# A recommender block on one core: logit rows in another order, and a prologue dealt out anew among the engines

## The chip, the core and the metric

One core of a Trainium2 chip. TensorE multiplies matrices and transposes, VectorE and ScalarE take its results out of PSUM and do the elementwise work, GpSimd does elementwise work on SBUF, SyncE issues most DMAs. The engines run side by side, each through its own instructions in order, and wait for each other on semaphores. The metric is the device time of one launch in microseconds; lower is better.

## The reference

Everything is float32. B = 512 queries, S = 50 history items each, D = 256 features, H = 4 heads of 64, A = 64 hidden units.

```python
act_in = concat([qe, history, qe - history, qe * history])      # qe: the query, repeated over S
h = prelu(act_in @ W1.T + b1, a1)
h = prelu(h @ W2.T + b2, a2)
scores = where(mask, h @ W3.T + b3, -inf)
interest = softmax(scores) @ history                            # per query
q = query @ Wq.T + bq;  k = history @ Wk.T + bk;  v = history @ Wv.T + bv
p = softmax(where(mask, q . k / sqrt(64), -inf))                # per query and head
mha = (p @ v) @ out_w.T + out_b
z = concat([interest, mha]) @ Wo.T + bo
out = prelu(layernorm(z) * ln_w + ln_b, ao)
```

The keys are never formed: a head's query is multiplied with Wk first (tile `kq`), so a logit is a product of `kq` with the raw history. Nor are the values: the raw history is pooled by `p`, and the pooled rows (tile `heads`) are then multiplied with Wv.

## The kernel before

**The sets.** The 512 queries go in 26 sets: 25 of G x E = 4 x 5 = 20 queries and a last one of 12. A set's history (1 MB) lies in one of six ring buffers `hist`. The four groups g of a set use four 32-row strips of the array. A strip holds, for its e = 5 queries, the four head rows of each query and the interest row of each: 25 rows. The logit row of query b and head h is row 4b + h of its strip before the change; the interest rows come behind them.

**A step.** For set n TensorE does the first layer (16 matmul instructions of 500 columns; a float32 matmul shows as two instructions in the trace), turns half of the next set's history (`turn`), transposes the weights of the set before (`turn_p`), does the logits and the second layer of n, turns the other half of n+1, pools the rows of n-1 (`pool_rows`) and does the scores of n. ScalarE copies the turned history out (`hT`), VectorE multiplies it by the query (`times_query`, `qhT`), adds the query's part `u` and does the PReLUs. Six sets (the fourth block has four, the last one four) make a block. At its end the pooled head rows, which `take_heads` has collected, go through Wv (`block_values`: 16 instructions, whose moving operand is `heads`) and through the output matrices (`block_mix`); the layer norm runs on GpSimd, for the last block on VectorE.

**The prologue**, in the order of each engine's own program:

- TensorE: 24 transposes to warm up, the query turned, q = query x Wq, `turn(0, 0)`, the query's part of layer one (`u_done`), `turn(0, 1)`; then `prepare_heads`: four pairs of matmuls for `kq`, behind waits for Wk, for q and for `u_ready`; then the first layer of set 0, which waits for all eight copies of ScalarE. The two matmuls of a pair use the two halves of the array's rows and run side by side. Then `turn_rows` (the row selectors transposed), `turn(1, 0)` and `prepare_masks`: the bias product `qbk` and the mask products of all 26 sets.
- VectorE: `sign`, `w1T`, `w1uT`, the first two sets' query copies (`first_queries`), `sum_rows`, `small_weights` (w2T, w3, `bk_x`), `times_query(0, 0)`, `u` (`keep_query_part`), `row_sums`, `times_query(0, 1)`, then its half of the copies into `kq` (`keep_heads`).
- ScalarE: qT out of PSUM, q, `hT` twice, its half of the `kq` copies, the selectors (`keep_rows`).
- GpSimd: identity, the mask's two DMAs, memsets, six selects, two memsets of `kq`, a DMA, the query copies for the other 24 sets (`rest_of_queries`, q_rest), the mask's conversion from int32 to bf16 (`keep_masks`).

Each mask row is later scaled by ScalarE into `own`, given its shift by GpSimd (`own_masks`), and a mask tile per set is made from it.

**The two strided tiles.** A copy into `kq` writes a head's five columns four words apart (L750, L911); `block_values` reads `heads` four words apart:

```python
act.copy(view(kq, c * NS * G * 32 + h, [(32, NF * G), (H, E)]), ...)
view(heads, (((t % 2) * C + c) * BLK + k0) * G * H * E + h, [(H * E, sets), (H, e)])
```

**The end.** After the last set: `turn_pooled(24)`, `turn_p(25)`, a product that puts the bias into PSUM, `block_values` of three sets, `pool_rows(25)`, six transposes that only keep TensorE busy (`stay_warm`), `turn_pooled(25)`, six more, the last set's `block_values`, the output products, the layer norm.

Of the kernel before, what the change touches and what calls it, by code (L numbers as in the profile page):

```python
# [45 lines left out]
def rec_kernel(nc, mask, query, history, w1_t, wq_t, wk, wv_t, out_w, wo_t, columns, rows, out):  # L46
# [4 lines left out]
    H = 4  # L51
# [21 lines left out]
    STAY_WARM = 6  # L73
    LOGITS, SOFT, HEADS, FIRST = 5, 6, 7, 2
    KQ_BANKS = ((2, 5), (3, 4), (6, 7), (2, 5))
# [10 lines left out]
    with ExitStack() as ctx:  # L86
# [17 lines left out]
        heads = sb("heads", [P, 2, C, BLK * G, H * E])  # L104
# [176 lines left out]
        def _(pool):  # L281
# [6 lines left out]
            pool.dma_start(mask_i[:, :, :], mask[0:NF * GB, :].rearrange("(n b) s -> b n s", b=GB)  # L288
                           ).then_inc(ld_mask, 16)
            pool.dma_start(mask_i_last[:, :], mask[NF * GB:B, :]).then_inc(ld_mask_last, 16)  # L290
# [3 lines left out]
            for sel in (is_head, is_head_last):  # L294
                pool.memset(sel[:, :, :], 1.0).then_inc(cleared, 1)
            for sel in (is_int, is_int_last):
                pool.memset(sel[:, :, :], 0.0).then_inc(cleared, 1)
            pool.wait_ge(cleared, 8)


            for sel, e in ((is_head, E), (is_head_last, E_LAST)):
                pool.affine_select(out=sel[:, :, :], in_=sel[:, :, :], compare_op=ALU.is_ge, fill=0.0, base=0,
                                   pattern=[[-32, G], [-H, e]], channel_multiplier=1).then_inc(rows_made, 1)
            pool.wait_ge(rows_made, 2)
            for sel, e in ((is_head, E), (is_head_last, E_LAST)):
                pool.affine_select(out=sel[:, :, :], in_=sel[:, :, :], compare_op=ALU.is_ge, fill=0.0, base=H - 1,
                                   pattern=[[32, G], [H, e]], channel_multiplier=-1).then_inc(rows_made, 1)
# [5 lines left out]
            pool.memset(kq[:, :, 0:NF * G, H * E:32], 0.0).then_inc(cleared, 1)  # L313
            pool.memset(kq[:, :, NF * G:NS * G, H * E_LAST:32], 0.0).then_inc(cleared, 1)
# [37 lines left out]
            def rest_of_queries():  # L352

                pool.wait_ge(query_kept, C)
                for c in range(C):
                    pool.tensor_copy(view(q_two, c * J * B + FIRST_Q * J * GB,
                                          [(2 * E, (NF - FIRST_Q) * G), (E, J), (1, E)]),
                                     view(qT, c * B + FIRST_Q * GB, [(E, (NF - FIRST_Q) * G), (0, J), (1, E)])
                                     ).then_inc(q_rest, 1)
                    pool.tensor_copy(view(q_two, c * J * B + NF * J * GB, [(2 * E_LAST, G), (E_LAST, J), (1, E_LAST)]),  # L360
                                     view(qT, c * B + NF * GB, [(E_LAST, G), (0, J), (1, E_LAST)])).then_inc(q_rest, 1)

            def keep_masks():
                pool.wait_ge(ld_mask, 16)
                pool.tensor_scalar(mask_b[:, :, :].rearrange("b n (j s) -> b n j s", j=J),
                                  mask_i[:, :, :].rearrange("b n (s j) -> b n j s", j=J), 0.0, -1.0, ALU.is_equal,
                                  ALU.mult).then_inc(mask_ready, 1)
                pool.wait_ge(ld_mask_last, 16)
                pool.tensor_scalar(mask_b_last[:, :].rearrange("b (j s) -> b j s", j=J),
                                  mask_i_last[:, :].rearrange("b (s j) -> b j s", j=J), 0.0, -1.0, ALU.is_equal,  # L370
                                  ALU.mult).then_inc(mask_ready, 1)

# [30 lines left out]
        def _(pe):  # L403
# [22 lines left out]
            def first_layer(n):  # L426
# [53 lines left out]
            def turn_p(n):  # L480
# [5 lines left out]
                if n == 0:  # L486

                    pe.wait_ge(own_kept, 4)
# [15 lines left out]
            def turn_pooled(n):  # L504
# [6 lines left out]
                if n == 3:  # L511

                    pe.wait_ge(b_mix_ready, 1)
                for t in range(NB):
                    if n == BLOCKS[t][1] + 1:

                        pe.wait_ge(z_ready, t + 1)
# [28 lines left out]
            def step(n):  # L546
# [4 lines left out]
                if n == 0:  # L551
                    turn_rows()
# [4 lines left out]
                if n == 0:  # L557
                    prepare_masks()
                if here(1):
                    turn_p(n - 1)  # L560
                for t in done:

                    pe.wait_ge(heads_ready, n - 1)
                    block_values(t, bank[HEADS][:, D:2 * D], 0, BLOCKS[t][1] - BLOCKS[t][0], E, 0, True)
                if here(0):
# [50 lines left out]
            def prepare_heads():  # L616


                pe.wait_ge(ld_wk, 16)
                pe.wait_ge(q_kept, C)  # L620
                pe.wait_ge(u_ready, 2)
                for i in range(H):
                    t, c = i // 2, i % 2
                    if i == H - 1:

                        pe.wait_ge(kq_kept_a, 2)
                        pe.wait_ge(kq_kept_v, 2)
                    for odd in range(2):
                        side = slice(odd * HD, (odd + 1) * HD)
                        mm(bank[KQ_BANKS[i][odd]][:, :], wk_n[side, t, c * P:(c + 1) * P], q_e[side, t, :]  # L630
                           ).then_inc(kq_done, 1)

            def prepare_masks():


                pe.wait_ge(kq_kept_a, 2 * H)
                pe.wait_ge(kq_kept_v, 2 * H)
                pe.wait_ge(bk_ready, 1)
                for t in range(C):
                    ins = mm(bank[LOGITS][:, :], bk_x[:, t, :, :].rearrange("p g m -> p (g m)"), q_e[:, t, :],  # L640
                             t == 0, t == C - 1)
                ins.then_inc(qbk_done, 1)

                pe.wait_ge(rows_kept, 2)
                pe.wait_ge(mask_ready, 2)
                for x in range(3):
                    n0, n1 = 10 * x, min(10 * x + 10, NF)
                    ins = mm(bank[(3, 6, 7)[x]][:, 0:(n1 - n0) * S], to_row[:, :],
                             mask_b[:, n0:n1, :].rearrange("b n s -> b (n s)"))
# [486 lines left out]
```

## Time and profile before

| | us |
|---|---|
| median of 3 runs | 291.38 (290.4 to 291.86) |
| the profiled execution | 291.66 |
| its span, first to last instruction | 289.9 |
| TensorE busy | 272.1 (94%) |
| VectorE busy | 171.8 (59%) |
| ScalarE busy | 111.0 (38%) |
| GpSimd busy | 68.6 (24%) |
| mean granted TensorE clock | 0.985 |

The time is the span and 1.76 us around it. All times of instructions are from the span's start. An operation's line is that of kernel.py; L405 is the helper through which nearly all matmuls go, so there the tiles tell which matmul it is. A row of the timeline merges like neighbours: its count of instructions stands behind the x.

### The profile page before, as it was taken

What the parts mean: (1) busy time and instruction counts of PE and PEld (TensorE: products, weight loads), DVE (VectorE), ACT (ScalarE), POOL (GpSimd) and SP (SyncE); (2) the same over time, 40 slices, a digit from 0 to 9 for tenths busy, and PEclk for the clock granted to TensorE, in tenths of its full rate; (3) what the DMA queues carried; (4) which work ended last, traced back from release to release, by engine and by line L of the source; (5) the groups of instructions that cost most, each with busy time, mean ns of one, the idle gap of its engine ahead of it and who ended that gap; (6) DMA issues with size and microseconds to landing.
All of it is one profiled execution on the core that took longest, in us unless ns stands there. A gap on an engine that the chain in (4) does not pass through costs nothing.

```text
span 289.9 us, 5884 instructions
## 1 busy us (share of the span) xinstructions
PE 272.1 (94%) x2436; PEld 145.1 (50%) x2436; DVE 171.8 (59%) x360; ACT 111.0 (38%) x197; POOL 68.6 (24%) x92
## 2 busy tenths in 40 slices
PE   7938989999999999999999999999999999998992
PEld 6713444564455446454555464545554654455551
DVE  2995565864575654655756546557666465573623
ACT  3415434443444334244443333445434334452220
POOL 8910090000000000860000008500000095000540
PEclk9977999999999999999999999999999999999998
DMA  7999003134233440443134404523345030000000
GB/s 185 372 371 341 1 1 117 54 123 148 75 81 136 147 145 2 145 163 101 68 127 145 147 0 145 164 90 92 112 146 147 1 87 17 2 0 2 2 11 10
DMA packets 17751, 30.61 MB, mean 106 GB/s; under 512 B 2290, under 2 KB 4436, under 8 KB 17726
## 3 DMA queue, kind: packets, MB, share of 16 engines
q1 hardware_dynamic: 16174, 29.00, 30.1%
q0 software_dynamic: 368, 0.95, 1.0%
q10 hardware_dynamic: 1184, 0.30, 0.6%
q8 instruction: 19, 0.31, 0.4%
q14 instruction: 6, 0.05, 0.0%
HBM read 29.72 MB, written 0.52 MB: 104 GB/s over the span
## 4 chain that ended last, share of the span: by engine, by line
PE 83%; DVE 7%; issue 4%; POOL 3%; DMA 2%; ACT 1%; POOLq 0%; ACTq 0%; DVEq 0%
PE psum L405 64%; PE psum L421 14%; PE psum L519 2%; DMA w_n<-in_w_t_dram 2%; PE psum L490 2%; DVE is_row L871 1%; DVE h L962 1%; DVE w1uT L859 1%; POOL zn L335 0%; DVE qhT L955 0%; DVE heads L1003 0%; POOL y L344 0%; DVE h L976 0%; POOL rstd L333 0%; ACT kq L750 0%
## 5 line engine op out<-in xcount | busy, mean ns | idle before, releaser
L759 ACT COPY hT<-psum 128x1000 f32<-128x1000 f32 (+1 forms) x52 | 50.9, 979 | 77.8 <-PE psum L421 76.8
L955 DVE TENSOR_TENSOR qhT<-hT,q_two 128x1000 f32<-128x1000 f32 (+1 forms) x52 | 62.1, 1194 | 11.2 <-ACT hT L759 8.6
L962 DVE TENSOR_TENSOR h<-psum,u 128x500 f32<-128x500 f32 (+1 forms) x26 | 17.4, 670 | 62.5 <-PE psum L405 62.5
L421 PE MATMUL psum<-ident,hist 125*128 125x125 f32 (+1 forms) x416 | 53.7, 272 | 0.0
L405 PE MATMUL psum<-hT,w1T 128*64 128x500 f32 (+1 forms) x208 | 48.7, 588 | 1.2 <-ACT kq L752 1.2
L421 PEld LDWEIGHTS psum<-ident,hist 125*128 125x128 f32 (+1 forms) x416 | 44.5, 141 | 10.3 <-issue 10.2
L405 PE MATMUL psum<-qhT,w1T 128*64 128x500 f32 (+1 forms) x208 | 47.4, 576 | 0.0
L323 POOL TENSOR_TENSOR masks<-other,own 128x250 f32<-128x250 f32 x25 | 15.5, 635 | 98.1 <-DVE small L984 97.9
L976 DVE SCALAR_TENSOR_TENSOR h<-h,columns_c 128x500 f32<-128x500 f32 (+1 forms) x26 | 19.4, 745 | 19.4 <-ACT h L766 12.8
L405 PEld LDWEIGHTS psum<-qhT,w1T 128*64 128x64 f32 x208 | 15.1, 137 | 27.9 <-issue 25.8
L405 PE MATMUL psum<-hist,p_w 125*32 125x256 f32 (+1 forms) x416 | 27.8, 385 | 0.2 <-DVE p_w L995 0.2
L405 PE MATMUL psum<-hT,kq 128*32 128x250 f32 (+1 forms) x416 | 27.0, 377 | 0.2 <-issue 0.2
L333 POOL TENSOR_TENSOR rstd<-rstd,minus_half 120x1 f32<-120x1 f32 (+1 forms) x4 | 5.4, 1358 | 88.0 <-DVE rstd L1021 88.0
L405 PEld LDWEIGHTS psum<-hT,w1T 128*64 128x64 f32 x208 | 12.7, 136 | 26.1 <-issue 18.7
L777 ACT ACTIVATE log_p<-log_t,small 128x250 f32<-128x250 f32 (+1 forms) x26 | 13.0, 501 | 27.8 <-DVE small L984 27.8
L970 DVE SCALAR_TENSOR_TENSOR h<-h,columns_c 128x500 f32<-128x500 f32 (+1 forms) x26 | 19.6, 755 | 0.0
L766 ACT ACTIVATE h<-psum,b_s 128x500 f32<-128x500 f32 (+1 forms) x17 | 11.3, 668 | 16.6 <-PE psum L405 16.6
L784 ACT ACTIVATE pooled<-psum,small 128x256 f32<-128x256 f32 x26 | 12.3, 473 | 13.1 <-PE psum L405 12.4
L405 PE MATMUL psum<-h,w2T 64*64 64x250 f32 (+1 forms) x208 | 16.8, 393 | 0.2 <-DVE h L970 0.2
L405 PE MATMUL psum<-h,w_x 128*32 128x250 f32 x200 | 15.2, 375 | 1.1 <-DVE h L976 1.1
L405 PEld LDWEIGHTS psum<-hist,p_w 125*32 125x32 f32 (+1 forms) x416 | 10.9, 109 | 10.1 <-issue 5.1
L405 PEld LDWEIGHTS psum<-hT,kq 128*32 128x32 f32 x416 | 10.9, 109 | 8.3 <-issue 1.8
(146 smaller groups left out, 267.0 us busy)
## 6 DMA issues: line engine op xcount, KB each, us to landing
hist<-in_history_dram SPq DMA_DIRECT2D x50, 512.0 KB, 4.7
hist<-in_history_dram SPq DMA_DIRECT2D x2, 300.0 KB, 3.9
query_n<-in_query_dram SPq DMA_DIRECT2D x2, 256.0 KB, 4.1
woT<-in_wo_t_dram SPq DMA_DIRECT2D x1, 512.0 KB, 12.1
rows_b<-in_rows_dram POOLq DMA_DIRECT2D x1, 384.0 KB, 6.2
out_dram<-y POOLq DMA_DIRECT2D x3, 120.0 KB, 4.9
w_n<-in_w_t_dram ACTq DMA_DIRECT2D x1, 256.0 KB, 5.0
wqT<-in_wq_t_dram SPq DMA_DIRECT2D x1, 256.0 KB, 5.5
```

What stands on the lines that cost most here:

```text
L323: pool.tensor_tensor(masks[:, n % 4, 0:e * S].rearrange("p (j e s) -> p j e s", j=J, e=e), o[:, :].unsqueeze(1).unsqueeze(3).to_broadcast( ...
L405: return pe.matmul(o, l, r, start=first, stop=last, skip_group_check=True)
L421: ins = pe.transpose(bank[c][:, x * rows_:(x + 1) * rows_], hist[0:rows_, n % RING, 2 * ab + g, j, c * P:(c + 1) * P], ident[0:rows_, 0:ro ...
L490: ins = pe.transpose(bank[SOFT][0:rows_, j * P:(j + 1) * P], log_p[:, j * rows_:(j + 1) * rows_], ident[:, :])
L759: act.copy(hT_of(n, ab), psum[:, 0:2, 0:width]).then_inc(hT_ready, 1)
L766: act.activation(h2[:, :, 0:w], psum[:, one:two + 1, 0:w], ACT.Identity, bias=b2_s[:, :]).then_inc(h2_sum, 1)
L777: act.activation(log_p[:, 0:w], log_t[:, 0:w], ACT.Exp, bias=small[:, n % 2:n % 2 + 1], scale=-1.0, accum_out=small[:, 2 + n % 2:3 + n % 2 ...
L784: act.activation(pooled[:, :], bank[SOFT][:, D:2 * D], ACT.Copy, scale=small[:, 4 + n % 2:5 + n % 2]).then_inc(pooled_kept, 1)
L955: dve.tensor_tensor(view(qhT, ab * 2 * W, dims), view(hT, (n % 2) * C * 4 * W + ab * 2 * W, dims), q_two[:, :, at:at + count].unsqueeze(3) ...
L962: dve.tensor_tensor(h1[:, 0:count * SJ].rearrange("p (x s) -> p x s", s=SJ), bank[FIRST + n % 3][:, 0:count * SJ].rearrange("p (x s) -> p ...
L970: dve.scalar_tensor_tensor(h1[:, 0:w], h1[:, 0:w], a1_c[:, :], h1[:, 0:w], ALU.mult, ALU.max).then_inc(h1_ready, 1)
L976: dve.scalar_tensor_tensor(h2[:, :, 0:w], h2[:, :, 0:w], a2_c[:, :], h2[:, :, 0:w], ALU.mult, ALU.max).then_inc(h2_ready, 1)
```

## The change

1. **Row order.** Logit row of head h and query b: h x 5 + b instead of 4b + h (in the last set h x 3 + b). So the copies into `kq` and `bk_x` write runs of five words, `heads` gets the head as its outer dimension, and `block_values` reads runs of 20 words. The row selector for the heads is made by four selects a tile instead of two.
2. **Who does what.** VectorE converts the mask; the query copies for the other sets are shared by ScalarE (first half of the features) and VectorE; the mask's DMAs are issued by ScalarE; the memsets of `kq` come first on GpSimd.
3. **Order.** VectorE: `small_weights` ahead of `sum_rows`, then `row_sums`, the query copies, the mask, `u`, and only then the multiplication by the query, with the `kq` copies in between. TensorE: the first two key pairs no longer wait for `u`; the fourth comes behind the first layer of set 0, in banks 4 and 5; the masks of sets 0 to 19 come before the logits of set 0, the others in step 1; `qbk` has bank 3.
4. **End.** `pool_rows(25)` comes ahead of the three sets' `block_values`, and five transposes stand where six stood.

The core of the diff:

```diff
-    STAY_WARM = 6
-    KQ_BANKS = ((2, 5), (3, 4), (6, 7), (2, 5))
+    STAY_WARM = 5
+    LOGITS, SOFT, HEADS, FIRST, QBK = 5, 6, 7, 2, 3
+    KQ_BANKS = ((2, 5), (3, 4), (6, 7), (4, 5))
-        heads = sb("heads", [P, 2, C, BLK * G, H * E])
+        heads = sb("heads", [P, 2, H, BLK, C * G * E])
 # GpSimd
-            pool.dma_start(mask_i[:, :, :], ...
-            pool.dma_start(mask_i_last[:, :], ...
+            pool.memset(kq[:, :, 0:NF * G, H * E:32], 0.0).then_inc(cleared, 1)
...
+            for h in range(H):
+                for sel, e in ((is_head, E), (is_head_last, E_LAST)):
+                    at_least(pool, rows_made, 2 * h)
+                    pool.affine_select(out=sel[:, :, :], in_=sel[:, :, :], compare_op=ALU.not_equal, fill=1.0,
+                                       base=-h * e, pattern=[[-32, G], [-1, e]], ...
...
-            rest_of_queries()
-            keep_masks()
             pool.wait_ge(other_made, 2)
             pool.wait_ge(shift_made, 4)
-            pool.wait_ge(own_kept, 4)
+            pool.wait_ge(own_kept, 1)
             own_masks(0, 2)
...
                 if n == 2:
+                    pool.wait_ge(own_kept, 4)
                     own_masks(2, NS)
 # TensorE, first_layer
                 if n == 0:
-                    pe.wait_ge(kq_kept_a, 2 * H)
+                    pe.wait_ge(kq_kept_a, 2)
                 if n == 1:
-                    pe.wait_ge(own_kept, 1)
+                    pe.wait_ge(qbk_picked, 2)
 # block_values
-                                     view(heads, (((t % 2) * C + c) * BLK + k0) * G * H * E + h,
-                                          [(H * E, sets), (H, e)]), c == 0, c == C - 1)
+                                     view(heads, (((t % 2) * H + h) * BLK + k0) * C * G * E + c * G * e,
+                                          [(C * G * E, k1 - k0), (1, G * e)]), c == 0, c == C - 1)
 # TensorE, step
                 if n == 0:
-                    turn_rows()
+                    prepare_heads(H - 1)
...
                 if n == 0:
-                    prepare_masks()
+                    turn_rows()
+                    prepare_bias()
+                    first_masks()
...
+                if n == 0:
+                    pe.wait_ge(kq_kept_a, 2 * H)
+                    pe.wait_ge(kq_kept_v, 2 * H)
...
+                if n == 1:
+                    last_masks()
 # prepare_heads(i)
+                if i == 0:
+                    pe.wait_ge(ld_wk, 16)
+                    pe.wait_ge(q_kept, C)
+                if i == 2:
+                    pe.wait_ge(u_ready, 2)
+                if i == H - 1:
+                    pe.wait_ge(kq_kept_v, 4)
 # TensorE, end
+            pool_rows(NS - 1)
             pe.wait_ge(heads_ready, NS - 1)
             block_values(NB, bank[4], 0, NF - BLOCKS[NB][0], E, 0, False)
-            pool_rows(NS - 1)
             stay_warm(STAY_WARM, bank[1])
 # ScalarE
+            act.dma_start(mask_i[:, :, :], mask[0:NF * GB, :].rearrange("(n b) s -> b n s", b=GB)
+                          ).then_inc(ld_mask, 16)
...
+                act.copy(view(kq, c * NS * G * 32 + h * E, [(32, NF * G), (1, E)]),
+                         bank_view(from_, 0, [(E, NF * G), (1, E)])).then_inc(kq_kept_a, 1)
...
             keep_query()
+            rest_of_queries()
             keep_q()
             take_turned(0, 0)
             take_turned(0, 1)
-            keep_heads()
-            keep_rows()
+            for i in range(H - 1):
+                keep_heads(i)
 # VectorE, take_heads
-                dve.tensor_copy(view(heads, ((t % 2) * C * BLK + n - b0) * G * H * E,
-                                     [(BLK * G * H * E, C), (H * E, G), (1, H * e)]),
-                                bank_view(HEADS, 0, [(P, C), (32, G), (1, H * e)]))
+                dve.tensor_copy(view(heads, ((t % 2) * H * BLK + n - b0) * C * G * E,
+                                     [(e, C * G), (BLK * C * G * E, H), (1, e)]),
+                                bank_view(HEADS, 0, [(32, C * G), (e, H), (1, e)]))
 # VectorE, order
             first_queries()
+            small_weights()
             sum_rows()
             dve.wait_ge(rows_summed, 2)
-            small_weights()
+            row_sums()
+            rest_of_queries()
+            keep_masks()
+            keep_query_part()
             dve.wait_ge(q_two_ready, C)
             times_query(0, 0)
-            keep_query_part()
-            row_sums()
+            keep_heads(0)
             times_query(0, 1)
-            keep_heads()
+            keep_heads(1)
+            keep_heads(2)
             dve.wait_ge(u_ready, 2)
```

In step 0 VectorE does `keep_heads(3)` behind `prelu1`, then `pick_bias` and `row_shifts` as before; ScalarE does its own `keep_heads(3)` ahead of the next `hT`, then `keep_rows` and the masks of sets 0 to 19, and those of the other sets in step 1.

## Rows read from the trace of the kernel before

**Rows 1.** The page: the chain that ended last, by engine, shares of the span.
```profile
PE 83%; DVE 7%; issue 4%; POOL 3%; DMA 2%; ACT 1%; POOLq 0%; ACTq 0%; DVEq 0%
```

**Rows 2.** Timeline, prologue: start, length (us), engine, line, operation, [idle before, releaser].
```profile
7.80 2.61 DVE L859 TENSOR_SCALAR w1uT<-w_c,sign 128x128 f32<-128x128 f32 x1
8.33 0.96 POOL L356 COPY q_two<-qT 128x920 f32<-128x920 f32 x1
...
10.45 4.60 POOL L365 TENSOR_SCALAR mask_b<-mask_i 20x1250 bf16<-20x1250 int32 x1
10.55 3.93 DVE L871 TENSOR_TENSOR is_row<-is_head,is_int 128x20 f32<-128x20 f32 x1
...
13.09 1.04 PE L421 MATMUL psum<-ident,hist 125*128 125x125 f32 x8
...
19.08 6.62 PE L405 MATMUL psum<-q_e,wk_n 64*128 64x512 f32 x16 [4.95 <-DVE u L901]
```

**Rows 3.** Stretches: busy time (instructions) by engine, granted TensorE clock, DMA share, GB/s.
```profile
20.00:24.00 4.00, 4.00 (x12) 1.83 (x10) 2.89 (x5) 2.14 (x4) 0.00 (x0) 0.50 1.05 385
...
25.00:26.00 1.00, 0.70 (x4) 0.00 (x0) 0.93 (x3) 0.93 (x3) 0.00 (x0) 1.00 1.05 385
```

**Rows 4.** Timeline of TensorE: first layers of sets 0 and 1, mask products between.
```profile
26.91 1.90 PE L405 MATMUL psum<-hT,w1T 128*64 128x500 f32 x8 [1.21 <-ACT kq L752]
28.61 1.88 PE L405 MATMUL psum<-qhT,w1T 128*64 128x500 f32 x8
...
33.31 0.70 PE L405 MATMUL psum<-mask_b,to_row 20*128 20x500 bf16 x3
...
38.58 1.90 PE L405 MATMUL psum<-hT,w1T 128*64 128x500 f32 x8
```

**Rows 5.** Timeline of VectorE, the operations that the change moves past each other.
```profile
14.60 0.77 DVE L879 TENSOR_SCALAR w2T<-columns_c,sign 64x64 f32<-64x64 f32 x2
...
16.95 1.20 DVE L955 TENSOR_TENSOR qhT<-hT,q_two 128x1000 f32<-128x1000 f32 x1
18.07 0.73 DVE L898 TENSOR_SCALAR u<-psum,b_s 128x500 f32<-128x500 f32 x1
...
19.57 1.19 DVE L955 TENSOR_TENSOR qhT<-hT,q_two 128x1000 f32<-128x1000 f32 x1
```

**Rows 6.** Groups by line and shape: count, busy us, mean ns, idle before.
```profile
L1051 DVE COPY outb_x<-columns_c 128x256 f32<-128x256 f32 x1 | 0.3, 285 | 0.0
L911 DVE COPY kq<-psum 128x500 f32<-128x500 f32 x4 | 4.2, 1042 | 1.8 <-PE psum L405 1.7
L750 ACT COPY kq<-psum 128x500 f32<-128x500 f32 x4 | 4.2, 1043 | 7.3 <-PE psum L405 7.3
```

**Rows 7.** Timeline at the end of the first block (three blocks end so).
```profile
108.51 0.32 DVE L1003 COPY heads<-psum 128x160 f32<-128x160 f32 x1
...
108.99 1.92 PE L405 MATMUL psum<-heads,wvT 128*64 128x120 f32 x16 [0.45 <-DVE interest L1006]
...
110.84 1.05 PE L405 MATMUL psum<-hT,kq 128*32 128x250 f32 x16
```

**Rows 8.** Timeline at the end of the kernel.
```profile
278.29 0.42 DVE L995 COPY p_w<-psum 75x256 f32<-75x256 f32 x1
...
278.61 1.08 PE L405 MATMUL psum<-heads,wvT 128*64 128x60 f32 x16
...
279.62 1.07 PE L405 MATMUL psum<-hist,p_w 75*32 75x256 f32 x16
...
281.33 0.39 PE L519 MATMUL psum<-ident,pooled 128*128 128x128 f32 x2
```

**Rows 9.** DMA issues: KB each, us from issue to landing.
```profile
mask_i<-in_mask_dram POOLq DMA_DIRECT2D x1, 97.7 KB, 6.4
```

**Rows 10.** Timeline: GpSimd's shift of the masks beside VectorE.
```profile
37.97 1.52 DVE L955 TENSOR_TENSOR qhT<-hT,q_two 128x1000 f32<-128x1000 f32 x1
...
38.40 3.16 POOL L375 TENSOR_TENSOR own<-own,shift 128x1200 f32<-128x1200 f32 x1
```

More of the change, by code:

```diff
@@ L614, in prepare_query @@
                 turn(0, 1)
[L616 to L649, printed above, removed]
[L650 to L657 removed]
+            def prepare_heads(i):
+                t, c = i // 2, i % 2
+                if i == 0:
[5 more added lines that the diff above has]
+                    pe.wait_ge(kq_kept_v, 4)
+                for odd in range(2):
+                    side = slice(odd * HD, (odd + 1) * HD)
+                    mm(bank[KQ_BANKS[i][odd]][:, :], wk_n[side, t, c * P:(c + 1) * P], q_e[side, t, :]
+                       ).then_inc(kq_done, 1)
@@ L666, in turn_rows, with prepare_bias, own_mask, first_masks @@
                              ident[:, :]).then_inc(rows_turned, 1)
+            def prepare_bias():
+                pe.wait_ge(bk_ready, 1)
+                for t in range(C):
+                    ins = mm(bank[QBK][:, :], bk_x[:, t, :, :].rearrange("p g m -> p (g m)"), q_e[:, t, :],
+                             t == 0, t == C - 1)
+                ins.then_inc(qbk_done, 1)
+            def own_mask(into, n0, n1):
+                mm(into[:, 0:(n1 - n0) * S], to_row[:, :], mask_b[:, n0:n1, :].rearrange("b n s -> b (n s)")
+                   ).then_inc(own_done, 1)
+            def first_masks():
+                pe.wait_ge(rows_kept, 2)
+                pe.wait_ge(mask_ready, 2)
+                own_mask(bank[SOFT], 0, 10)
+                own_mask(bank[HEADS], 10, 20)
+                pe.wait_ge(cleared, 10)
+                pe.wait_ge(w2T_ready, 1)
+                pe.wait_ge(w3_ready, 1)
+            def last_masks():
+                pe.wait_ge(own_kept, 2)
+                own_mask(bank[HEADS], 20, NF)
+                mm(bank[HEADS][:, 5 * S:6 * S], to_row_last[:, :], mask_b_last[:, :]).then_inc(own_done, 1)
             def mix_weights():
@@ L719, in _, with rest_of_queries @@
                           w1_t.rearrange("(i p) a -> p i a", p=P)).then_inc(ld_w1, 16)
+            act.dma_start(mask_i[:, :, :], mask[0:NF * GB, :].rearrange("(n b) s -> b n s", b=GB)
+                          ).then_inc(ld_mask, 16)
+            act.dma_start(mask_i_last[:, :], mask[NF * GB:B, :]).then_inc(ld_mask_last, 16)
+            def rest_of_queries():
+                act.wait_ge(query_kept, 2)
+                act.copy(view(q_two, FIRST_Q * J * GB, [(2 * E, (NF - FIRST_Q) * G), (E, J), (1, E)]),
+                         view(qT, FIRST_Q * GB, [(E, (NF - FIRST_Q) * G), (0, J), (1, E)])).then_inc(q_rest, 1)
             def keep_query():
@@ L798, in step @@
                     take_exp(n - 1)
+                if n == 0:
+                    keep_heads(H - 1)
                 if here(-1):
@@ L829, in _ @@
             take_turned(0, 1)
-            keep_heads()
-            keep_rows()
+            for i in range(H - 1):
+                keep_heads(i)
             for n in range(NS + 1):
@@ new lines, in rest_of_queries @@
+            def rest_of_queries():
+                dve.wait_ge(query_kept, 2)
+                c = 1
+                dve.tensor_copy(view(q_two, c * J * B + FIRST_Q * J * GB,
+                                     [(2 * E, (NF - FIRST_Q) * G), (E, J), (1, E)]),
+                                view(qT, c * B + FIRST_Q * GB, [(E, (NF - FIRST_Q) * G), (0, J), (1, E)])
+                                ).then_inc(q_rest, 1)
+                for c in range(C):
+                    dve.tensor_copy(view(q_two, c * J * B + NF * J * GB, [(2 * E_LAST, G), (E_LAST, J), (1, E_LAST)]),
+                                    view(qT, c * B + NF * GB, [(E_LAST, G), (0, J), (1, E_LAST)])).then_inc(q_rest, 1)
```

123 lines of the change are left out of this document (49 added, 74 removed).

## The prediction

> **What bounds the kernel now.** The chain of waits comes first: followed back from the last instruction it lies on TensorE for 83% of the span [rows 1]. So an edit counts if it takes work or a wait off TensorE, and in three places only: the prologue, the ends of the blocks, the tail. An ordinary step is TensorE work without a gap, and no edit touches it but for single instructions.
>
> The timeline of the prologue is read next. TensorE ends the turning of set 0 at 13.09 + 1.04 = 14.13 and stands for 4.95 us, until VectorE has made `u` [rows 2]. VectorE is late because it stood itself: `w1uT`, 128 elements a row, takes 2.61 us and ends with GpSimd's query copies; `is_row`, 20 elements, takes 3.93 us beside GpSimd's mask conversion of 4.60 us [rows 2]. The view by stretches shows what the pause costs on top: behind it TensorE has 0.50 of its clock (1.2 GHz) from 20 to 24 us, and the full 2.4 GHz is back at 25 [rows 3]. So the four key pairs take 6.62 us [rows 2]. The first layer of set 0 begins at 26.91 [rows 4].
>
> At a block's end `block_values` takes 110.84 - 108.99 = 1.85 us for 16 instructions of 120 columns, 116 ns each [rows 7]. In the tail 16 of 60 columns take 1.01 us, 63 ns each [rows 8]. So a column costs 53 / 60 = 0.88 ns, and an instruction some 10 ns. The first layer pays (28.61 - 26.91) / 8 = 212 ns for 500 columns, 0.42 ns a column [rows 4], also in two halves of the array side by side. The difference between the two is the four-word step of `heads`. The copies into `kq`, which write at the same step, point that way: 500 elements take 1.04 us on both engines [rows 6], while `u`, 500 elements out of PSUM without that step, takes 0.73 us [rows 5].
>
> **The prologue, TensorE.** Without the wait for `u` the first pair can start at 14.13: q and Wk are there, as nothing else ended the wait [rows 2]. No pause, so I take the full clock: a pair costs half of 6.62 / 4, that is 0.83 us [rows 2, 3]. Three pairs end at 14.13 + 2.5 = 16.6, and the first layer starts there. It needs the product with the query for its second half, 1.7 us later [rows 4], at 18.3; the third pair needs `u` at 14.13 + 1.66 = 15.8. Both come from VectorE, so its queue decides whether TensorE stands.
>
> **The prologue, VectorE.** `w1uT` starts at 7.80; without GpSimd beside it, it costs at most the 0.29 us of a copy of twice its size [rows 6], so it ends at 8.1. The first query copies: under 0.5, to 8.6. `small_weights` from 14.60 to 16.95 before: 2.35, to 10.95 [rows 5]. `sum_rows`: 0.3; `row_sums` at most 0.8 (19.57 less the end of `u` at 18.80 [rows 5]): to 12.0. GpSimd's selects are no bound for these: all its memsets and six selects were behind it at 8.33 [rows 2], and while four selects come, two DMA issues go. Now the two operations that no row shows on VectorE. The query copy of 920 elements: 1.1 us at the rate of `times_query` (1000 in 1.20 [rows 5]), 0.55 if such a copy goes twice as fast; the nearest row, GpSimd's 0.96 [rows 2], is close to the upper end, which I take, with 0.3 for two small ones: 13.4. The mask, 1250 elements: 1.5 us at that rate, 0.75 at twice it, 4.60 if VectorE needed as long as GpSimd; I take 1.5 and 0.2 for the last set, as one element at a time is what VectorE's rows show: 15.1. `u` 0.9: 16.0. `times_query` 1.1: 17.1. The first `kq` copy, now in runs of five words: 0.73 like `u` up to 1.04 as before, plus 0.2 for the last set; with 0.73, 18.0. `times_query` 1.2: 19.2, against 18.3 wanted. With the lower prices it ends at 17.9. So TensorE stands between 0 and 0.9 us; I take 0.3. First layer at 16.9 instead of 26.91: **10.0 us**. ScalarE's share of the copies is covered by its wait for the key pairs; its query copy lies ahead of q, where it waited for TensorE.
>
> **Between the first layers of sets 0 and 1** the same chain runs as now (bias product, `pick_bias`, shifts, `times_query`, second PReLU, scores), since VectorE still waits for the bias product with the shifts, the next `times_query` and that PReLU queued behind it, and for that PReLU the scores. It gets longer by the fourth pair: **-0.83**. The mask products of six sets leave it: 300 of 1300 columns, with their start 0.2 us of the 0.7 [rows 4], and come back in step 1, which has no gap on TensorE: zero in all. Their ScalarE copies lie ahead of a copy that waits for TensorE anyway; uncovered, they would cost 0.6 once.
>
> **Block ends.** `heads` read in runs: 10 + 0.42 x 120 = 61 ns instead of 116, 0.88 us less for each of three blocks; in the fourth (80 columns) 44 instead of 80 ns, 0.58 less. Sum **3.2**, bounds 0 and 3.4. Nothing else ends there to take it back: the values' copy on ScalarE has the logits, the second layer and a turn beside it. `take_heads` is on this path (TensorE waited 0.45 us behind it [rows 7]). It writes 32 runs of five words instead of eight of 20: 0.32 us if the order costs nothing, 0.46 at the ratio of 1.04 to 0.73. I take 0.05 us at each of four ends: **-0.2**, bounds 0 and -0.6.
>
> **Tail.** `pool_rows(25)` can start when `p_w` is there, at 278.71, not at 279.62 [rows 8]. It ends at 279.7; the three sets' `block_values` take 16 x 36 ns = 0.58 instead of 1.01, to 280.3. Five transposes at 0.7 / 6 each, to 280.87. `turn_pooled` was at 281.33 [rows 8]: **0.45**, bounds 0 (should the scaled copy of the pooled rows end later than those transposes) and 0.6.
>
> **Sum.** 10.0 - 0.83 + 3.2 - 0.2 + 0.45 = 12.6. The profiled execution, 289.9 of span and 1.76 around it, becomes 279.0. It lies 0.28 above the median of the runs, so the forecast against the median is 291.38 - 12.6 = **278.7**.
>
> **Rivals.** *The step of four words isn't what makes `block_values` slow.* Then 3.2 and 0.43 fall away: 282.3. For it: no row shows `heads` read in runs. Against it: the copies into `kq`. The Trainium skill (SBUF — State Buffer, "Door 1", the note on cachelines) gives full bandwidth to accesses that stay in one 16-byte line, and puts how far one can step for free at four fp32 words; read so that four is still free, it speaks for this rival. The 1.04 us of the `kq` copies at a step of four words [rows 6] do not fit that reading. 8%.
>
> *VectorE's queue becomes the bound*, the mask conversion costing it GpSimd's 4.60. It then ends 3.1 later than 19.2, at 22.3, and TensorE stands 4.0 instead of 0.3: 282.4. For it: an int32 operand on 20 rows, which no VectorE row shows. Against it: GpSimd is not VectorE, and every VectorE row of this size goes at an element a cycle or so. 9%.
>
> *GpSimd's shift of 24 sets' masks* (3.16) now falls into step 2 and holds VectorE back. A whole hold costs up to 3.2 once: 281.9. Against it: beside that operation `times_query` took 1.52 instead of 1.20 [rows 10], a stretch, which a step's slack would hide. The Trainium skill (SBUF — State Buffer, "Who interferes with whom") has it that a VectorE instruction with two SBUF inputs and a GpSimd one that reads SBUF contend, and that in the two-port modes the other engine is blocked for the whole instruction. `is_row` agrees, as it stood nearly as long as the mask conversion [rows 2]; the stretch of 0.3 us does not. 3%.
>
> *Slower: the mask's load is late.* It now stands third in ScalarE's DMA queue, while the DMA engines are full until at least 26 us [rows 3], and VectorE waits for it with `u`, both `times_query` and the copies behind it. If it lands at T, the last `times_query` ends 5.8 us later (1.7 + 0.9 + 1.1 + 0.9 + 1.2) and the first layer starts at T + 4.1. The other terms leave 2.6 us to lose, so from T = 26.91 + 2.6 - 4.1 = 25.4 the kernel is slower than now; at T = 27, 293. Against it: this load landed 6.4 us after its issue through GpSimd's queue [rows 9] with the engines as full. 3%, and 2% for a landing just before that, no change.
>
> **How the numbers follow.** The forecast's case, 276.5 to 281, gets 75%; the first three rivals hold 20% and end within 282.5; no change 2%, slower 3%. The range of 276.5 to 282.7 takes in the bounds of the unknown prices and the first three rivals. A measurement of this kernel can tell about 0.5% (1.5 us) from no change: faster 0.95, same 0.02, slower 0.03.
>
> **What would show it.** The first key pair near 14.1 with the full clock behind it; pairs of 0.83 us; the first layer of set 0 near 17 and that of set 1 near 29.4; `is_row` and `w1uT` without their microseconds; the mask conversion on VectorE near 1.5; `kq` copies near 0.73; `block_values` of 120 columns near 1.0 us; `turn_pooled` of the last set some 0.45 earlier against the scores of set 25. I'd be wrong if TensorE stands before the third pair or in the middle of the first layer for more than 1 us, if the clock falls again, or if the 120-column products keep their 116 ns.

## The result and the profile after

| | before | after |
|---|---|---|
| median, us | 291.02 (290.4 to 291.86) | 279.3 (278.79 to 279.7) |
| the profiled execution | 291.66 | 279.46 |
| its span | 289.9 | 277.7 |
| TensorE busy | 272.1 | 265.9 (96%) |
| mean granted clock | 0.985 | 0.995 |

The ratio is 0.9595 [0.9563, 0.9626]: faster by 4.05%, 11.7 us between the medians and 12.2 between the two spans. The forecast was 278.7, in a range of 276.5 to 282.7.

The page after, chain that ended last, by engine (against [rows 1]):

```profile
PE 86%; DVE 4%; issue 4%; POOL 3%; DMA 2%; SPq 0%; POOLq 0%; DVEq 0%
```

The timeline of the prologue after, VectorE and TensorE (against [rows 2], [rows 4] and [rows 5]):

```profile
7.51 0.28 DVE L865 TENSOR_SCALAR w1uT<-w_c,sign 128x128 f32<-128x128 f32 x1
7.81 3.72 PE L377 MATMUL psum<-qT,wqT 128*128 128x256 f32 x16 [0.83 <-DMA wqT<-in_wq_t_dram]
...
10.00 0.18 DVE L877 TENSOR_TENSOR is_row<-is_head,is_int 128x20 f32<-128x20 f32 x1
...
11.03 0.63 DVE L925 COPY q_two<-qT 128x920 f32<-128x920 f32 x1
...
11.74 1.44 DVE L935 TENSOR_SCALAR mask_b<-mask_i 20x1250 bf16<-20x1250 int32 x1
...
13.61 0.74 DVE L904 TENSOR_SCALAR u<-psum,b_s 128x500 f32<-128x500 f32 x1 [0.34 <-PE psum L377]
...
14.53 2.85 PE L377 MATMUL psum<-q_e,wk_n 64*128 64x512 f32 x12
...
15.73 0.68 DVE L916 COPY kq<-psum 128x500 f32<-128x500 f32 x1
...
16.41 1.19 DVE L982 TENSOR_TENSOR qhT<-hT,q_two 128x1000 f32<-128x1000 f32 x1
...
17.31 1.90 PE L377 MATMUL psum<-hT,w1T 128*64 128x500 f32 x8
19.04 1.85 PE L377 MATMUL psum<-qhT,w1T 128*64 128x500 f32 x8
...
29.15 0.63 PE L377 MATMUL psum<-h,w_x 128*32 128x250 f32 x8 [1.17 <-DVE h L1003]
29.71 1.90 PE L377 MATMUL psum<-hT,w1T 128*64 128x500 f32 x8
```

The three-microsecond operations are gone: `w1uT` takes 0.28 instead of 2.61, `is_row` 0.18 instead of 3.93. VectorE has `u` before TensorE asks for it; it even waits 0.34 us for the product that `u` is made from. TensorE goes from the turned history into the key pairs (14.53) and on into the first layer without a stop, at the full clock, as the view by stretches shows (the granted clock stands third from the end of a row; in the last stretch it was 0.50 before, [rows 3]):

```profile
12.00:16.00 4.00, 4.00 (x36) 2.64 (x36) 3.52 (x6) 2.70 (x5) 0.00 (x0) 1.00 1.03 383
16.00:20.00 4.00, 4.00 (x22) 1.35 (x20) 2.93 (x7) 1.78 (x6) 0.00 (x0) 1.00 1.08 360
20.00:24.00 4.00, 4.00 (x23) 1.93 (x20) 2.08 (x4) 1.69 (x4) 0.00 (x0) 1.00 1.05 384
```

The end of the first block after (against [rows 7]) and the tail (against [rows 8]):

```profile
99.88 0.32 DVE L1030 COPY heads<-psum 128x160 f32<-128x160 f32 x1
...
100.36 1.04 PE L377 MATMUL psum<-heads,wvT 128*64 128x120 f32 x16 [0.45 <-DVE interest L1033]
...
101.33 1.05 PE L377 MATMUL psum<-hT,kq 128*32 128x250 f32 x16
...
266.95 1.07 PE L377 MATMUL psum<-hist,p_w 75*32 75x256 f32 x16
267.95 0.68 PE L377 MATMUL psum<-heads,wvT 128*64 128x60 f32 x16
268.56 0.77 PE L382 MATMUL psum<-ident 128*128 128x128 f32 x5
269.16 0.38 PE L494 MATMUL psum<-ident,pooled 128*128 128x128 f32 x2
```

`block_values` now takes 101.33 - 100.36 = 0.97 us, where it took 1.85; with 60 columns 0.61 instead of 1.01. The wait of 0.45 us ahead of it is what it was.

Measured between the starts of the sets' first layers, the 12.2 us of span split up without a rest:

| stretch | before | after | gained |
|---|---|---|---|
| start to the first layer of set 0 | 26.91 | 17.31 | 9.60 |
| set 0 to set 1 | 11.67 | 12.40 | -0.73 |
| set 1 to set 2 | 8.71 | 8.95 | -0.24 |
| steps that end blocks 1 to 3, each | 13.04 | 12.16 | 0.88, 0.86, 0.87 |
| step that ends block 4 | 12.15 | 11.56 | 0.59 |
| first layer of set 25 to the end | 18.94 | 18.56 | 0.38 |

### The profile page after: what moved, and what is told of

It reads as the page before. It is cut to its first block, busy times and chain, and to the rows that moved or that the text cites. A ratio compares the mean times of both kernels' runs of the same rounds, so it can differ in the third digit from the quotient of the medians.

```text
span 277.7 us, 5890 instructions
## 1 busy us (share of the span) xinstructions
PE 265.9 (96%) x2434; PEld 141.8 (51%) x2434; DVE 165.6 (60%) x365; ACT 110.2 (40%) x198; POOL 62.1 (22%) x88
## 4 chain that ended last, share of the span: by engine, by line
PE 86%; DVE 4%; issue 4%; POOL 3%; DMA 2%; SPq 0%; POOLq 0%; DVEq 0%
PE psum L377 66%; PE psum L393 16%; PE psum L494 3%; DMA wqT<-in_wq_t_dram 2%; PE psum L462 2%; DVE h L989 1%; POOL zn L329 0%; DVE heads L1030 0%; POOL y L338 0%; DVE qhT L982 0%; POOL rstd L327 0%; SPq L255 0%; POOL zn L340 0%; POOL zn L334 0%; DVE h L1003 0%
## 5 line engine op out<-in xcount | busy, mean ns | idle before, releaser
L317 POOL TENSOR_TENSOR masks<-other,own 128x250 f32<-128x250 f32 x25 | 16.7, 686 | 89.3 <-DVE small L1011 89.0
L377 PEld LDWEIGHTS psum<-hT,w1T 128*64 128x64 f32 x208 | 12.6, 136 | 24.8 <-issue 17.8
L783 ACT ACTIVATE pooled<-psum,small 128x256 f32<-128x256 f32 x26 | 12.3, 473 | 12.2 <-PE psum L377 11.5
L494 PEld LDWEIGHTS psum<-ident,pooled 128*128 128x128 f32 x52 | 5.2, 140 | 19.1 <-issue 18.7
```

What stands on the lines that cost most here:

```text
L317: pool.tensor_tensor(masks[:, n % 4, 0:e * S].rearrange("p (j e s) -> p j e s", j=J, e=e), o[:, :].unsqueeze(1).unsqueeze(3).to_broadcast( ...
L377: return pe.matmul(o, l, r, start=first, stop=last, skip_group_check=True)
L494: ins = pe.transpose(bank[HEADS][:, c * P:(c + 1) * P], pooled[:, c * P:(c + 1) * P], ident[:, :])
L783: act.activation(pooled[:, :], bank[SOFT][:, D:2 * D], ACT.Copy, scale=small[:, 4 + n % 2:5 + n % 2]).then_inc(pooled_kept, 1)
```

## The experiments

The theory: the block ends gain by the step of `heads`, the prologue by VectorE's freed queue and by the clock. Each run's ratio is to the kernel before, measured beside it (medians 290.8 to 291.4).

**1. The step alone.** The kernel after, but a set's 20 head rows stored query by query again:

```diff
 # take_heads
-view(heads, ((t % 2) * H * BLK + n - b0) * C * G * E, [(e, C * G), (BLK * C * G * E, H), (1, e)])
+view(heads, ((t % 2) * BLK + n - b0) * H * C * G * E, [(H * e, C * G), (1, H), (H, e)])
 # block_values
-view(heads, (((t % 2) * H + h) * BLK + k0) * C * G * E + c * G * e, [(C * G * E, k1 - k0), (1, G * e)])
+view(heads, ((t % 2) * BLK + k0) * H * C * G * E + c * G * H * e + h, [(H * C * G * E, k1 - k0), (H, G * e)])
```

> The changed kernel, but heads is stored as before within a set's 20 rows: take_heads writes it with a step of four words and block_values reads it with a step of four words. All else is the changed kernel. Theory (the step of four words halves the rate of the moving operand): the 16 instructions of 120 columns take 1.85 us again instead of 0.97, those of 80 columns 1.29 instead of 0.70, those of 60 columns 1.0 instead of 0.6; 3 x 0.88 + 0.59 + 0.4 = 3.6 us more, 282.9, and up to 283.5 if take_heads gets slower by its writes. Rival (something else in the change made them fast, for instance what runs beside them): they stay at 0.97 us, 279.3.

283.11 us, ratio 0.9713 [0.9691, 0.9736]. Its timeline at the end of the first block and in the tail:

```profile
99.63 0.45 DVE L1030 COPY heads<-psum 128x160 f32<-128x160 f32 x1
...
100.16 1.94 PE L377 MATMUL psum<-heads,wvT 128*64 128x120 f32 x16 [0.51 <-DVE interest L1033]
...
102.03 1.05 PE L377 MATMUL psum<-hT,kq 128*32 128x250 f32 x16
...
271.14 1.08 PE L377 MATMUL psum<-heads,wvT 128*64 128x60 f32 x16
```

The products are as slow as before, and the four steps take 13.11, 13.10, 13.09 and 12.19 us, 3.44 more in sum. From the first layer of set 25 to the end it takes 18.87, against 18.56. So the step costs the time, and the rival by which it doesn't falls. `take_heads` takes 0.45 when it writes four words apart and 0.32 when it writes runs, whether of 20 words (before) or of five (after).

**2. GpSimd back in the prologue.** The kernel after, but GpSimd makes the 24 sets' query copies and converts the mask:

```diff
 # VectorE
-            rest_of_queries()
-            keep_masks()
 # ScalarE
-            rest_of_queries()
 # GpSimd, behind its selects and memsets: the copies (q_rest) and both conversions
+            pool.tensor_copy(view(q_two, ...), view(qT, ...)).then_inc(q_rest, 1)
+            pool.tensor_scalar(mask_b[...], mask_i[...], 0.0, -1.0, ALU.is_equal, ALU.mult)
```

> The changed kernel, but GpSimd makes the query copies and converts the mask again, and VectorE and ScalarE do neither; every order and wait of the other engines is the changed kernel's. Theory (GpSimd's SBUF work stops VectorE): small VectorE operations again take several us each while GpSimd works from 8 to 15 us, u is ready near 17.9 instead of 14.4, TensorE stands some 1.7 us before the third key pair and about 0.3 us in the first layer: 281.3 (280.5 to 282). Rival (only the new order of the waits counts; VectorE has less to do here): 279.3 or a little less.

280.91 us, ratio 0.9642 [0.962, 0.9664]; the timeline of its prologue:

```profile
10.66 4.55 POOL L362 TENSOR_SCALAR mask_b<-mask_i 20x1250 bf16<-20x1250 int32 x1
10.72 4.51 DVE L908 TENSOR_SCALAR w_x<-columns_c,sign 64x5 f32<-64x5 f32 x1
...
14.84 1.99 PE L394 MATMUL psum<-q_e,wk_n 64*128 64x512 f32 x8
...
17.06 0.73 DVE L920 TENSOR_SCALAR u<-psum,b_s 128x500 f32<-128x500 f32 x1
...
17.99 1.13 PE L394 MATMUL psum<-q_e,wk_n 64*128 64x512 f32 x4 [1.16 <-DVE u L923]
19.05 1.90 PE L394 MATMUL psum<-hT,w1T 128*64 128x500 f32 x8
```

An operation on five elements a row stands 4.51 us beside the conversion of 4.55. TensorE stands 1.16 us for `u`, where 1.7 was expected. The first layer lies 4.21 us behind the first key pair (14.84), against 2.78 in the kernel after: 1.43. From there to the first layer of set 1 it then takes 12.22 us instead of 12.40. So GpSimd's part is worth 1.2 us by these profiles, and 1.6 by the medians, when the order of the queue is already the new one. The Trainium skill (SBUF — State Buffer, "Who interferes with whom") lets a VectorE `tensor_scalar` contend with GpSimd for a shared pair of ports in its two-port modes, with one engine blocked for the other's whole instruction: these two rows agree.

**3. More work in VectorE's queue.** The mask converted three times, into two spare tiles first:

```diff
+                for spare in (spare0, spare1):
+                    dve.tensor_scalar(spare[...], mask_i[...], 0.0, -1.0, ALU.is_equal, ALU.mult)
```

> The changed kernel with the mask conversion done three times on VectorE (twice into spare tiles): 2.9 us more in its queue ahead of u. Theory (the queue has slack: u is ready 1.8 us before the third pair would start, the last product with the query 1.4 us before it is read): some 1.1 us of it shows before the third pair and 0.4 us in the first layer, 280.8. Rival A (VectorE's queue is already the bound of the prologue): all of it shows, 282.2. Rival B (it is covered altogether): 279.3.

280.22 us, ratio 0.9613 [0.9584, 0.9641]. Its timeline of the prologue:

```profile
11.99 2.80 DVE L937 TENSOR_SCALAR spare<-mask_i 20x1250 bf16<-20x1250 int32 x2
...
17.09 1.13 PE L378 MATMUL psum<-q_e,wk_n 64*128 64x512 f32 x4 [0.33 <-DVE u L908]
```

2.80 us more in the queue make the first layer 3.38 instead of 2.78 behind the first key pair (14.77), and its second half 0.09 later still: 0.7 us, half of what was expected. Step 0 gives part of it back (12.23 us to the first layer of set 1 instead of 12.40), so that 0.43 is left there. The queue had some 2 us to spare, partly because VectorE itself waited for the product behind `u`.

**4. The tail undone.** The kernel after with the old order and six transposes:

```diff
-            pool_rows(NS - 1)
             pe.wait_ge(heads_ready, NS - 1)
             block_values(NB, bank[4], 0, NF - BLOCKS[NB][0], E, 0, False)
+            pool_rows(NS - 1)
```

> The changed kernel with the old end: three sets' block_values ahead of pool_rows(25), six transposes instead of five. Theory: the stretch from the first layer of the last set to the end gets 0.38 us longer, the pooling starting 0.6 us later and TensorE reaching turn_pooled later; 279.7. Rival (the end is set by a chain that the order doesn't touch): 279.3.

279.26 us, ratio 0.9586 [0.9555, 0.9617]. Its timeline of the tail:

```profile
267.46 0.68 PE L377 MATMUL psum<-heads,wvT 128*64 128x60 f32 x16
268.07 1.07 PE L377 MATMUL psum<-hist,p_w 75*32 75x256 f32 x16
269.07 0.88 PE L382 MATMUL psum<-ident 128*128 128x128 f32 x6
```

From set 25 (259.81) to the end it takes 18.59, against 18.56: the order is worth 0.03 us, no more than the spread, as the unchanged tail takes 18.51 to 18.57 in runs 2, 3, 7, 8 and 9. With run 1 this leaves the tail's 0.38 to the 60-column products, 18.87 - 18.56 = 0.31, and 0.07 to the rest. Both products stand on TensorE one behind the other in either order.

**5. The clock alone.** The kernel before with 44 transposes of the identity ahead of the key pairs, where TensorE paused:

```diff
 # kernel before, prepare_heads
+                stay_warm(44, bank[HEADS])
                 pe.wait_ge(ld_wk, 16)
                 pe.wait_ge(q_kept, C)
                 pe.wait_ge(u_ready, 2)
```

> The kernel before with 44 more transposes of the identity on TensorE in front of the key pairs, so that it works through its wait for u (4.7 of 4.95 us); nothing else changes. Theory (the half clock behind the pause is a cost of its own): the clock stays at 1.00, a pair takes 0.83 us instead of 1.66, and the copies into kq (1.04 + 0.2 us a pair on each engine) set the pace; the first layer of set 0 starts near 24.5 instead of 26.9, 288.6. Rival (such transposes don't keep the clock, or the copies alone set the pace): 291.0.

289.27 us, ratio 0.9937 [0.9919, 0.9955]. Its timeline of TensorE:

```profile
13.82 4.97 PE L410 MATMUL psum<-ident 128*128 128x128 f32 x44
19.16 3.95 PE L405 MATMUL psum<-q_e,wk_n 64*128 64x512 f32 x16 [0.37 <-DVE u L902]
24.32 1.90 PE L405 MATMUL psum<-hT,w1T 128*64 128x500 f32 x8 [1.22 <-ACT kq L753]
```

The clock stays at 1.00 and the four pairs take 3.95 us instead of 6.62; behind them TensorE still stands for the copies. The first layer comes at 24.32 instead of 26.91. So the clock behind the pause was worth 2.6 us between these two profiles, and 1.6 by the medians.

**6. The wait alone.** The kernel before, with the wait for `u` moved from the first to the third key pair, and nothing else; then the same with 26 transposes in the pause that is left:

```diff
-                pe.wait_ge(u_ready, 2)
                 for i in range(H):
+                    if i == 2:
+                        stay_warm(26, bank[HEADS])    # second run only
+                        pe.wait_ge(u_ready, 2)
```

> The kernel before, with one edit of the change alone: the wait for u stands in front of the third key pair instead of the first. Theory: the first two pairs run at 14.1, and TensorE pauses for 3.2 instead of 4.95 us, until 18.95. If the clock falls in this pause too: third and fourth pair 1.66 each, first layer near 23.5, 287.6. If it holds: 0.83 each, first layer near 22.2, 286.3. Rival (VectorE's copies keep the first layer where it is, as they lie behind u and the first products): 290 to 291.

> The kernel before, with the wait for u moved from the first to the third key pair (as in the run that gained nothing) and 26 transposes of the identity, into the third pair's own bank, filling TensorE's pause of 2.8 us there. If the half clock behind that pause was what ate the gain, the clock stays 1.00, the third pair starts at 19.0 and the fourth at 21.9 as in that run (both wait for VectorE), the first layer of set 0 starts near 24.1 with halves of 1.7 us, and the time is 288.7 (288 to 289.4). If VectorE's late queue ate it, the second half of the first layer or the interval to set 1 takes the time back, and it stays near 291.

Without the transposes: 291.69 us, ratio 1.0027 [1.0012, 1.0041], no gain. Its timeline of TensorE, then two of its stretches:

```profile
14.24 1.99 PE L405 MATMUL psum<-q_e,wk_n 64*128 64x512 f32 x8
19.04 2.08 PE L405 MATMUL psum<-q_e,wk_n 64*128 64x512 f32 x4 [2.81 <-DVE u L902]
21.92 2.08 PE L405 MATMUL psum<-q_e,wk_n 64*128 64x512 f32 x4 [0.80 <-DVE kq L914]
25.19 3.60 PE L405 MATMUL psum<-hT,w1T 128*64 128x500 f32 x8 [1.20 <-ACT kq L753]
```

```profile
24.00:28.00 4.00, 2.81 (x8) 1.11 (x10) 1.05 (x2) 1.05 (x2) 0.00 (x0) 0.50 1.05 385
...
29.00:32.00 3.00, 3.00 (x20) 1.60 (x17) 1.34 (x2) 0.68 (x3) 0.00 (x0) 1.00 0.01 4
```

The first layer comes 1.7 us earlier than in the kernel before, and gives it back: the clock is still 0.50 there, so its first half takes 28.55 - 25.19 = 3.36 us instead of 1.70, and set 1 starts at 38.61 (before: 38.58). With the transposes: 289.08 us, ratio 0.9942 [0.9917, 0.9966], and the timeline of TensorE is:

```profile
14.61 1.99 PE L405 MATMUL psum<-q_e,wk_n 64*128 64x512 f32 x8
...
19.51 1.13 PE L405 MATMUL psum<-q_e,wk_n 64*128 64x512 f32 x4
21.88 1.13 PE L405 MATMUL psum<-q_e,wk_n 64*128 64x512 f32 x4 [1.24 <-ACT kq L754]
24.23 1.90 PE L405 MATMUL psum<-hT,w1T 128*64 128x500 f32 x8 [1.22 <-ACT kq L754]
```

The first layer, at the full clock, comes at 24.23, no better than the 24.32 of run 5, where the wait was left alone. Of the ten executions two, at 290.23 and 291.69 us, have a mean clock of 0.991 and 0.986; in the other eight it is 0.995 to 1.0, and they take 288.51 to 289.26. So the half clock is what ate the gain of the moved wait; and once the clock is kept, moving the wait is worth 0.1 us, because the copies of `kq` then set the start.

The 7 us between 24.2 and 17.3 need the rest of the change. Counted from the first key pair, the first layer comes after 9.62 us in this last run, after 4.21 in run 2, where GpSimd works as before, and after 2.78 in the kernel after. So the new order and the shorter copies into `kq` give 5.4 us: the third pair comes after 3.15 us instead of 4.90, as `u` is earlier (0.5 of this is transposes that ran on past `u`), and the first layer stands 1.06 behind the third pair instead of 4.72, as it no longer waits for the fourth pair and for all eight copies of ScalarE. The other 1.4 are GpSimd's. How much of the 5.4 the shorter copies give by themselves was not measured.

**7. The mask's queue.** The first key pair came at 14.53 instead of 14.13, because the product for q waited for Wq until 7.81. To see whether the mask's load, now issued by ScalarE, delays it, GpSimd issues it again, ahead of its memsets:

```diff
-            act.dma_start(mask_i[:, :, :], ...)
+            pool.dma_start(mask_i[:, :, :], ...)      # and mask_i_last
```

> The changed kernel with the mask's two loads issued by GpSimd, before its memsets, as in the kernel before. Theory (the 0.4 us by which the first key pair came later than forecast is Wq's load, 6.0 instead of 5.5 us to landing, and that is the mask's small packets, now in ScalarE's queue): Wq lands near 7.3 again, the first key pair starts near 14.1, 278.9. Rival (landings scatter from run to run): 279.3, and the start of the key pairs moves by chance.

279.51 us, ratio 0.9595 [0.9573, 0.9617]; the same product starts at 7.76, and the first layer at 17.26. Wq lands 6.0 us after its issue, as in the kernel after; in runs 1, 4 and 8, which leave the mask in ScalarE's queue, it lands after 5.3, 5.1 and 5.2. So the queue does not explain the late load.

In the profiles of runs 1, 4, 7 and 8, whose prologues differ in nothing but the mask's queue in run 7, that product starts at 7.58, 8.52, 7.76 and 7.05, and the first layer at 17.05, 17.99, 17.26 and 16.52, always 9.5 us behind it. In run 7, as in the kernel after, Wq ended the wait. In the other three it was ScalarE's copy of the turned query, and that came when it did because of TensorE itself: the query is turned behind the 24 transposes at the start, and these take 4.32 us in run 8 and 5.38 in run 4. Their rows in the two timelines:

```profile
1.52 4.32 PE L382 MATMUL psum<-ident 128*128 128x128 f32 x24 [1.52 <-POOL ident L285]
```

```profile
1.52 5.38 PE L382 MATMUL psum<-ident 128*128 128x128 f32 x24 [1.52 <-POOL ident L285]
```

The granted clock is shown as 1.00 through both. What makes these transposes short or long, and Wq early or late, was not found.

**8. The wait that was left.** `take_heads` ahead of the first PReLU in the steps that end a block:

```diff
+                at_end = n in [b1 + 2 for b0, b1 in BLOCKS[:NB]]
+                if at_end:
+                    take_heads(n - 2)
                 if here(0):
                     prelu1(n)
...
-                if here(2):
+                if here(2) and not at_end:
                     take_heads(n - 2)
```

> The changed kernel, with take_heads ahead of the first PReLU instead of behind it in the four steps that end a block. Theory (at a block's end TensorE waits for take_heads, 0.45 us at three ends and 0.74 at the fourth): these waits go, 2.1 us less, 277.2. Rival (the first PReLU is 0.5 us later and the second layer then waits for it): 278.5 to 279.3.

276.8 us, ratio 0.9508 [0.9485, 0.9532]. Its timeline at the first block's end:

```profile
98.38 0.30 DVE L1030 COPY heads<-psum 128x160 f32<-128x160 f32 x1
...
98.71 0.73 DVE L997 SCALAR_TENSOR_TENSOR h<-h,columns_c 128x500 f32<-128x500 f32 x1
...
99.04 1.04 PE L377 MATMUL psum<-heads,wvT 128*64 128x120 f32 x16
```

TensorE's wait is gone; the PReLU behind it is still in time for the second layer. The four steps take 11.64, 11.64, 11.63 and 10.85: 2.3 us less. Part of the 2.5 us between the medians can be the scatter of run 7.

**9. And step 0.** Run 8 with `times_query(1, 0)` moved into VectorE's wait for the bias product:

```diff
                     keep_heads(H - 1)
+                    times_query(1, 0)
                     pick_bias()
...
-                if here(-1):
+                if here(-1) and n > 0:
                     times_query(n + 1, 0)
```

> The kernel after, with take_heads ahead of the first PReLU in the four block-ending steps, and in step 0 the product with the query for the next set ahead of pick_bias, where VectorE otherwise stands 1.80 us for the bias product. The first change alone gave 276.8 us. In step 0 TensorE stands 1.17 us for the second PReLU on VectorE, which has times_query (1.19) ahead of it; moved into that idle time it costs 0.24 (it ends at 25.16, the bias product is there at 24.92). If that PReLU sets the wait, TensorE stands about 0.25 us and the time is 275.9 (275.4 to 276.4). If something else is late next in step 0 (ScalarE's half of the PReLU, the logits), the first layer of set 1 stays 12.4 behind that of set 0, and the time stays at 276.8.

276.07 us, ratio 0.9482 [0.9456, 0.9507]. Its timeline of step 0:

```profile
27.84 0.74 DVE L1003 SCALAR_TENSOR_TENSOR h<-h,columns_c 128x500 f32<-128x500 f32 x1 [0.39 <-ACT h L769]
...
28.63 0.63 PE L377 MATMUL psum<-h,w_x 128*32 128x250 f32 x8 [0.75 <-DVE h L1003]
```

TensorE's wait fell from 1.17 to 0.75 us, not to 0.25, and the step from 12.40 to 11.97: VectorE's half of the second PReLU now waits for a ScalarE operation on the same tile, 0.39 us, which is late next. The 0.43 us are read from the two profiles; the intervals of runs 8 and 9 overlap. This is the fastest version that was run, 3.2 us below the kernel after by the medians.

## Why the forecast held, and where its steps did not

**Prologue, 10.0 forecast, 9.60 measured.** The mechanism held: what is put into VectorE's queue makes TensorE stand behind `u` (runs 2 and 3), and the clock falls with the pause and stays with the work (runs 5 and 6). But in the kernel after the queue does not set the start; it has some 2 us to spare. Three sizes were off, and two of them cancelled. A pair costs 2.78 / 3 = 0.93 us, not 0.83: halving the 6.62 of [rows 2] took the whole of it for half clock, but the last of it ran at 1.00, as [rows 3] show. That is 0.28 for three pairs, against a stall of 0.3 for VectorE that was not there. What is left is the first pair, 0.40 late: 14.13 was taken from one execution, and the product for q ahead of it starts anywhere from 7.05 to 8.52 (run 7). The query copy took 0.63 us against the 1.1 that was taken, though the lower bound of 0.55 stood beside it; the mask took 1.44 against 1.5, a `kq` copy 0.68 against 0.73. The last `times_query` ended at 17.60, not 19.2, and was wanted at 19.04.

**Between sets 0 and 2, -0.83 forecast, -0.97 measured.** The fourth pair takes 21.87 - 20.81 = 1.06 us from start to start. The mask products were not "zero in all" but a gain of 0.2: from the first of them to the logits TensorE takes 25.34 - 24.82 = 0.52 us in step 0, where it took 34.27 - 33.31 = 0.96, and the moved ones cost 37.24 - 37.01 = 0.23 in step 1. The rest of step 0 is some 0.1 longer.

**Block ends, 3.2 less 0.2 forecast, 3.20 measured.** The working by columns held: 61 ns an instruction were forecast for 120 columns, 0.97 / 16 = 61 were measured; 44 for 80, and 253.75 - 253.05 = 0.70 us are 44. The step that failed is the cost of `take_heads`, taken at -0.2 by the ratio of the `kq` copies: it stayed at 0.32 us. The ratio belongs to the step, and `take_heads` never had it before or after; run 1 gave it one and got 0.45.

**Tail, 0.45 forecast, 0.38 measured.** The working began with `pool_rows` coming earlier; runs 1 and 4 showed that the order gave 0.03, within the spread, and the shorter products 0.31. The rival that priced those products at 0.43 of the 0.45 had the shares about right, and run 4's expectation had them wrong.

**The sum.** The four parts missed by -0.40, -0.14, +0.20 and -0.07, so the span fell by 12.2 instead of 12.6. The terms as recorded add up to 12.62, which makes 278.76, so 278.7 is rounded down. That the sum came this close is in part luck: where the product for q starts varies by 1.5 us from profile to profile, and the 3.20 at the block ends made up for half of the late first pair.

**The rivals.** By run 1 the step of four words is the cause. The Trainium skill (SBUF — State Buffer, "Door 1", the note on cachelines), read so that a step of four fp32 words is still free, does not agree: at that step 16 products of 120 columns take 1.87 us (102.03 - 100.16 in run 1), and 0.97 when `heads` is read in runs. The same note asks for at least two accesses to a 16-byte line, which a step of four fp32 words does not make; by that half of it the slow products agree. VectorE converts the mask in 1.44 us where GpSimd needs 4.55, and twice that conversion more costs 0.4 (run 3), so its queue was no bound. GpSimd's mask shift (2.83 us at 38.57 in step 2) lies beside a `times_query` of 1.20 us, and TensorE waits for nothing there. The mask's load was there when VectorE came to it at 11.74.

## What to carry to other kernels

A moved wait is worth what the engine behind it can start then: moved alone here, it gained nothing, because the producer's queue and the clock behind the pause stayed as they were. Before pricing the order of two operations on the bounding engine, ask whether they are on it in series anyway; then only their lengths count. And a wait of half a microsecond that recurs at every block's end was worth more (2.3 us) than all of GpSimd's part in the prologue (1.2 to 1.6), for an exchange of two operations on an engine that had time.

## What was not expected of the hardware

- A fp32 copy of 920 elements from SBUF to SBUF takes 0.63 us on VectorE, 0.68 ns an element; `times_query`, with two inputs, takes 1.2 ns.
- Transposes of the identity kept the granted clock at 1.00 over 4.97 us (run 5). Without them a pause of 2.81 us (run 6) brought it to 0.50, and the short bursts behind it, with stops of 0.80 and 1.20 us, left it there until after the 3.36 us half of the first layer.
- The write of a copy out of PSUM slows with its step too: 0.45 us against 0.32 for 160 elements (run 1), 1.04 against 0.68 for 500 ([rows 6] and after).
- In profiles that have the same work on TensorE up to there, the 24 transposes at the start take 4.32 to 5.38 us at a granted clock of 1.00, and Wq takes 5.1 to 6.2 us from issue to landing. So the product for q starts up to 1.5 us apart, 7.05 to 8.52 (runs 1 to 4, 7 to 9 and the kernel after).
